# Attention and feed-forward kernel: the order of the work ahead of the first batches is redone, with weights in halves and fifteen value fills over three banks

## What was changed

The loads of Wk and Wq are cut in halves of 8 heads each, and TensorE starts with 12 products of the identity. The first group's G goes to the bank g_ps and the three score banks in place of the banks that A uses, and A, G and W' are interleaved, with the value fills behind the scores of batch 0. The first 15 fills are dealt to steps 0, 1 and 2 as 8, 4 and 3 and go to three banks; "early" fills stand ahead of the step's last three. The rounding of the feed-forward weights moves to step 0, with its last operation on ScalarE. In the cut below several calls for step 0 are put on one line.

```diff
+FIRST_FILLS = ((0, 8), (8, 12), (12, 15))
+
+FIRST_BANKS = (3, 0, 2, 3, 0, 2, 3, 0, 2, 3, 2, 3, 2, 3, 2)
...
+def v_bank(n):
+    return FIRST_BANKS[n] if n < len(FIRST_BANKS) else 3
+
+
+def v_bank_free(n):
+
+    return max((m + 1 for m in range(n) if v_bank(m) == v_bank(n)), default=0)
...
-    ahead = range(V_LEAD + 1) if i == 0 else [V_LEAD]
-    return [(f, (i + a) // TURN) for a in ahead for f in range(V_FILLS)
-            if f * TURN // V_FILLS == (i + a) % TURN]
+    if i < V_LEAD:
+        return [(f, 0) for f in range(*FIRST_FILLS[i])]
+    return [(f, (i + V_LEAD) // TURN) for f in range(V_FILLS) if f * TURN // V_FILLS == (i + V_LEAD) % TURN]
...
         SETUP = (*free_ps, v_ps)
-        WP_BANK = (free_ps[0], free_ps[1], v_ps, free_ps[0])
-
-        wq_loaded = sem("wq_loaded")
-        wk_loaded = sem("wk_loaded")
+        FIRST_G = (g_ps, *(score_ps[:, n, :] for n in range(3)))
...
-            sp.dma_start(wk_raw, wk_d).then_inc(wk_loaded, 16)
-            sp.dma_start(wq_raw, wq_d).then_inc(wq_loaded, 16)
-            load_ctx(0, 0)
+            for half in range(2):
+                hs = slice(half * HEADS // 2, (half + 1) * HEADS // 2)
+                sp.dma_start(wk_raw[:, hs, :], wk_d[:, hs, :]).then_inc(wk_loaded[half], 16)
+                sp.dma_start(wq_raw[:, hs, :], wq_d[:, hs, :]).then_inc(wq_loaded[half], 16)
+                if half == 0:
+                    load_ctx(0, 0)
             load_x(0, 0)
...
@@ ScalarE (act)
...
-            xt_lead(0, g_ps[:, 0:TOKENS], 0)
-            for h in range(HEADS):
-                g_lead(SETUP[h % 4], h, 0, h)
+            def first_g(h0, h1):
+                for h in range(h0, h1):
+                    g_lead(FIRST_G[h % 4], h, 0, h)
 
             def step(i, j, g, turn):
                 k, p, q = j % GROUP, (j // GROUP) % 2, j % 2
-                fills = fills_at(i)
+                early, fills = fills_at(i)[:-3], fills_at(i)[-3:]
...
-                    act.activation(vst[0:rows, n // 2, n % 2 * 512:(n % 2 + 1) * 512], v_ps[0:rows, :], ACT.Copy)\
-                        .then_inc(v_copied, 1)
+                    act.activation(vst[0:rows, n // 2, n % 2 * 512:(n % 2 + 1) * 512], SETUP[v_bank(tv * V_FILLS + f)][0:rows, :],
+                                   ACT.Copy).then_inc(v_copied, 1)
+
+                def copy_early(n):
+                    if n < len(early):
+                        copy_v(*early[n])
...
+                def whole_weights():
+                    act.wait_ge(wf_step, 8)
+                    act.activation(tern[:, :, :], wf_raw, ACT.Copy, bias=-ROUND).then_inc(tern_ready, 1)
...
-                if i == 0:
-                    for c in range(HC):
-                        lead_wp(c)
-                    for f, tv in fills[:4]:
-                        copy_v(f, tv)
-                    fills = fills[4:]
+                if i == 0:
+                    ctx_hi_part(0, 0, 1); lead_at(0); lead_at(1); first_g(0, 4); lead_at(2); lead_at(3)
+                    first_g(4, 8); first_g(8, 12); first_g(12, 16); lead_wp(0)
+                    xt_lead(0, SETUP[3][:, 0:TOKENS], 0); lead_wp(1); ctx_hi_part(1, 1, 1); lead_wp(2); lead_wp(3)
+                copy_early(0)
+                copy_early(1)
+                copy_early(2)
                 copy_ht()
+                copy_early(3)
                 copy_next_g(0)
                 copy_pt(0)
+                copy_early(4)
                 copy_pt(1)
                 copy_next_g(1)
                 copy_pt(2)
...
-                for f, tv in fills[2:]:
-                    copy_v(f, tv)
+                copy_v(*fills[2]) if len(fills) > 2 else None
+                if i == 0:
+                    whole_weights()
@@ VectorE (dve)
-                    dve.tensor_scalar(wf_raw, wf_raw, -ROUND, 1.0, ALU.add, ALU.min).then_inc(wf_step, 1)
-                    dve.wait_ge(wf_step, 8)
-                    dve.tensor_scalar(tern[:, :, :], wf_raw, -1.0, None, ALU.max).then_inc(tern_ready, 1)
+                    dve.tensor_scalar(wf_raw, wf_raw, ROUND + 1.0, ROUND - 1.0, ALU.min, ALU.max).then_inc(wf_step, 1)
...
-                    for c in range(HC):
-                        split_wp(c)
+                if i == 0:
+                    split_at(0); split_at(1); first_g(0, 4); stats_pair(0, 0, 1, 0); stats_pair(0, 0, 1, 2)
+                    split_at(2); first_g(4, 8); split_at(3); first_g(8, 12); first_g(12, 16)
+                    split_xt(0, SETUP[3][:, 0:TOKENS], 0)
...
-                if i < 2:
-                    ternary_weights(i + 1)
+                if i == 0:
+                    split_wp(0); split_wp(1) ... split_wp(2) ... split_wp(3)
                 if scores:
                     s_max(0)
                 if scores:
                     s_max(1)
+                if i == 0:
+                    ternary_weights(0)
                 if scores:
                     s_shift(0)
+                if i == 0:
+                    ternary_weights(1); ternary_weights(2)
...
@@ TensorE (pe)
...
-            pe.wait_ge(wk_loaded, 16)
-            pe.wait_ge(wq_loaded, 16)
...
+            pe.wait_ge(ident_ready, 1)
+            for n in range(12):
+                pe.matmul(g_ps[:, 0:128], ident[:, :], ident[:, :], start=True, stop=True)
+            pe.wait_ge(ident_ready, 2)
...
+            def make_a(c):
+                pe.wait_ge(wk_loaded[c // 2], 16)
+                pe.wait_ge(wq_loaded[c // 2], 16)
+                for n in range(HC):
+                    h = c * HC + n
+                    last = pe.matmul(SETUP[c][0:CTX_DIM, n * DIM:(n + 1) * DIM], wk_raw[:, h, :], wq_raw[:, h, :],
+                                     start=True, stop=True)
+                last.then_inc(a_ready, 1)
+
+            def first_g(h0, h1):
+                if h0 == 0:
+                    pe.wait_ge(ctx_split, 1)
+                pe.wait_ge(at_split, h0 // HC + 1)
+                for h in range(h0, h1):
+                    if h >= 4:
+                        pe.wait_ge(g0_split, h - 3)
+                    make_g(FIRST_G[h % 4], 0, h)
+
+            def first_x():
+                pe.wait_ge(at_split, HC)
+                pe.wait_ge(xn_done, 1)
+                transpose_xn(0, 0, SETUP[3][:, 0:TOKENS])
...
-                        pe.wait_ge(g0_split, HEADS)
-                    if c == 3:
-                        pe.wait_ge(wp_split, 1)
+                    if c < 3:
+                        pe.wait_ge(at_split, c + 1)
+                    else:
+                        pe.wait_ge(xt_split, 1)
...
-                    if tv * V_FILLS + f >= 1:
-                        pe.wait_ge(v_copied, tv * V_FILLS + f)
-                    if tv * V_FILLS + f < HC:
-                        pe.wait_ge(wp_split, max(n + 1, 3))
+                    if v_bank_free(tv * V_FILLS + f) >= 1:
+                        pe.wait_ge(v_copied, v_bank_free(tv * V_FILLS + f))
+                    if tv * V_FILLS + f == 0:
+                        pe.wait_ge(wp_split, HC)
...
+                def average_weights():
+                    pe.wait_ge(wf_summed, 1)
+                    pe.wait_ge(wp_split, 2)
+                    pe.matmul(up_ps[:, 0:3], mean_ones[:, :], wsum[:, :], start=True, stop=True)\
+                        .then_inc(wmean_ready, 1)
...
                         if n == 0:
...
-                            elif i < 2:
-                                pe.wait_ge(wp_split, HC)
+                            else:
+                                pe.wait_ge(v_copied, 8)
...
-                    for c in range(HC):
-                        make_wp(c)
-                    for f, tv in fills[:4]:
-                        make_v(f, tv)
-                    fills = fills[4:]
-                    pe.wait_ge(wf_summed, 1)
-                    pe.matmul(down_ps[:, 0:3], mean_ones[:, :], wsum[:, :], start=True, stop=True)\
-                        .then_inc(wmean_ready, 1)
+                if i == 0:
+                    make_a(0); make_a(1); first_g(0, 4); make_a(2); make_a(3); first_g(4, 8); first_g(8, 12)
+                    make_wp(0); first_g(12, 16); first_x(); make_wp(1); make_wp(2); make_wp(3)
                 make_scores()
+                make_early(0)
+                make_early(1)
+                make_early(2)
+                make_early(3)
+                make_early(4)
                 make_next_g(0)
+                if i == 0:
+                    average_weights()
...
-                for f, tv in fills[2:]:
-                    make_v(f, tv)
+                make_v(*fills[2]) if len(fills) > 2 else None
```

More of the change, by code:

```diff
@@ L173, in build @@
         SETUP = (*free_ps, v_ps)
-        WP_BANK = (free_ps[0], free_ps[1], v_ps, free_ps[0])
-        wq_loaded = sem("wq_loaded")
-        wk_loaded = sem("wk_loaded")
+        FIRST_G = (g_ps, *(score_ps[:, n, :] for n in range(3)))
+        wq_loaded = [sem("wq_loaded0"), sem("wq_loaded1")]
+        wk_loaded = [sem("wk_loaded0"), sem("wk_loaded1")]
```

(179 more changed lines are left out.)

## The program it belongs to

```python
xn = layernorm(x)
q, k, v = split_heads(xn @ Wq), split_heads(ctx @ Wk), split_heads(ctx @ Wv)
attn = softmax(q @ k.T * 64 ** -0.5)
x = x + merge_heads(attn @ v) @ Wo + bo
h = layernorm(x)
gate, up = bitlinear(h, w_gate), bitlinear(h, w_up)
out = x + bitlinear(silu(gate) * up, w_down)
# bitlinear: activations rounded to 8 bits by row, weights to -1, 0, 1 by their mean size
```

## Where the time went without the edit

| | |
|---|---|
| time, median of 3 runs | 716.5 us (715.1 to 716.93) |
| profiled execution, its own time | 714.72 us |
| its span, first to last instruction | 712.9 us |
| TensorE (PE) busy | 666.2 us, 93% |
| VectorE (DVE) busy | 638.3 us, 90% |
| ScalarE (ACT) busy | 554.9 us, 78% |
| GpSimd (POOL) busy | 509.1 us, 71% |
| granted TensorE clock, mean | 0.973 of full speed |

### Profiler output for the unedited kernel

The page is one execution under the profiler, slowest core; times in us unless marked ns, Lnnn a source line. Parts: engine busy times, 40 slices in busy tenths (PEclk is TensorE's granted clock), DMA queues, the critical chain, the costliest instruction groups (busy, mean ns, idle before and its releaser), DMA issues.

```text
span 712.9 us, 14876 instructions
## 1 busy us (share of the span) xinstructions
PE 666.2 (93%) x4578; PEld 575.2 (81%) x4578; DVE 638.3 (90%) x1698; ACT 554.9 (78%) x1321; POOL 509.1 (71%) x794
## 2 busy tenths in 40 slices
PE   5879999999999999999999999999999999999874
PEld 5757888888888888888888888888888888888662
DVE  2655999999999999999999999999999999999994
ACT  2545888888888888888888888988898888888653
POOL 4025877877887788878877787778777877888440
PEclk9778999999999999999999999999999999999996
DMA  7045454655546564555536574555646564555510
GB/s 193 22 120 126 127 150 128 165 139 146 131 118 155 130 177 129 147 128 148 157 99 161 129 191 128 132 131 129 161 123 166 129 161 128 139 132 120 150 52 16
DMA packets 169454, 94.68 MB, mean 133 GB/s; under 512 B 5536, under 2 KB 164896, under 8 KB 169248
## 3 DMA queue, kind: packets, MB, share of 16 engines
q1 hardware_dynamic: 169376, 93.73, 51.5%
HBM read 49.14 MB, written 44.56 MB: 131 GB/s over the span
## 4 chain that ended last, share of the span: by engine, by line
PE 55%; DVE 21%; POOL 12%; issue 7%; ACT 3%; DMA 1%; SPq 0%; DVEq 0%; POOLq 0%; ACTq 0%
PE score_ps L931 11%; PE free_ps L915 6%; POOL prob L402 5%; PE score_ps L953 4%; PE score_ps L957 4%; PE v_ps L893 4%; DVE prob L726 4%; PE score_ps L954 3%; POOL g_lo L395 3%; PE v_ps L895 3%; PE v_ps L894 3%; PE g_ps L839 3%; PE g_ps L840 3%; PE g_ps L841 3%; DVE rowsum L730 2%
## 5 line engine op out<-in xcount | busy, mean ns | idle before, releaser
L395 POOL TENSOR_TENSOR g_lo<-g_full,g_hi 128x308 fp32r<-128x308 f32 x240 | 191.2, 797 | 81.2 <-ACT g_full L503 79.9
L402 POOL TENSOR_TENSOR prob<-prob,rowrcp 128x924 f32<-128x924 f32 (+1 forms) x128 | 163.0, 1274 | 12.8 <-DVE rowrcp L735 12.8
L931 PE MATMUL score_ps<-vp,prob_t 128*128 128x128 f32 (+1 forms) x1280 | 154.6, 276 | 1.9 <-DVE prob L726 1.9
L931 PEld LDWEIGHTS score_ps<-vp,prob_t 128*128 128x128 f32 (+1 forms) x1280 | 148.9, 193 | 2.8 <-DVE prob L726 2.7
L479 ACT ACTIVATE g_hi<-g_ps 128x308 fp32r<-128x308 f32 x240 | 104.8, 437 | 15.7 <-PE g_ps L841 9.8
L511 ACT ACTIVATE vst<-v_ps 122x512 f32<-122x512 f32 (+1 forms) x160 | 99.4, 621 | 17.0 <-PE v_ps L895 15.1
L503 ACT ACTIVATE g_full<-g_ps 128x308 f32<-128x308 f32 x240 | 105.9, 441 | 0.0
L719 DVE TENSOR_REDUCE rowmax<-score_ps 128x12 f32<-128x924 f32 (+1 forms) x128 | 96.0, 792 | 10.5 <-PE score_ps L957 10.5
L730 DVE TENSOR_REDUCE rowsum<-prob 128x12 f32<-128x924 f32 (+1 forms) x128 | 95.2, 784 | 8.6 <-ACT prob L523 8.6
L538 ACT ACTIVATE ht<-free_ps 128x512 bf16<-128x512 bf16 x64 | 38.2, 597 | 83.1 <-PE free_ps L976 83.1
L726 DVE TENSOR_TENSOR prob<-score_ps,rowmax 128x924 f32<-128x924 f32 (+1 forms) x128 | 100.8, 789 | 0.0
(11 more groups left out here) (115 smaller groups left out, 1484.3 us busy)
## 6 DMA issues: line engine op xcount, KB each, us to landing
vp<-vp_dram SPq DMA_DIRECT2D x64, 576.0 KB, 5.2
vp_dram<-vst SPq DMA_DIRECT2D x64, 308.0 KB
vp_dram<-vst SPq DMA_DIRECT2D x32, 256.0 KB
vp_dram<-vst SPq DMA_DIRECT2D x32, 180.0 KB
x_in<-x_dram SPq DMA_DIRECT2D x16, 256.0 KB, 5.1
vp_dram<-vst SPq DMA_DIRECT2D x32, 128.0 KB
out_dram<-out_sb SPq DMA_DIRECT2D x16, 256.0 KB, 4.8
vp<-vp_dram SPq DMA_DIRECT2D x64, 40.0 KB, 5.2
```

The costliest lines, as they stand in the source:

```text
L395: pool.tensor_tensor(lo, g_full[:, n % 2, :].rearrange("p (b k) -> p b k", b=GROUP), hi.bitcast(F32), ALU.subtract).then_inc(g_split, 1)
L402: pool.tensor_tensor(part, part, rowrcp[:, j % 2, h0:h1].unsqueeze(2) .broadcast_to([128, h1 - h0, KEYS]), ALU.mult).then_inc(p_ready, 1)
L931: last = pe.matmul(y_ps, prob_t[0:P_ROWS[c], c, :], vp[0:P_ROWS[c], s, c, :], start=(c == 0), stop=(c == P_CHUNKS - 1))
```

## Forecast, written ahead of the run

The prediction took VectorE's splits and statistics to bound the head, then the store in step 0. Batch 2 17.7 us earlier, less 2 for a copy, gave about 16 us: 716.5 - 16 = 700.5 us, range 695 to 707.

## On the chip

The kernel now needs 2.8% less time.

The changed kernel takes 696.43 us, median of 4 runs (694.26 to 697.97), beside 716.71 us for the kernel before (715.1 to 717.92, 4 runs). The ratio is 0.9716, with a 95% interval of 0.9682 to 0.975: 20.3 us less. The profiled execution took 697.97 us, the longest of the four, and its span is 696.2 us.

The account below looks back on a forecast made before the run.

Parts of the forecast that it names:

- Batch 0's scores near 23 us: In the head: batch 0's scores would start near 23 us, where they started at 40.66 before.
- VectorE's 13 us of splits and statistics: In the head from about 8 us: VectorE's splits and statistics stay on the path, some 13 us.
- Halving the loads saves 2.7 us of waiting: Ahead of the first product: half of the 6.33 us weight transfer is removed, an estimated 2.7 us.
- Step 0 keeps its 16.3 us because of the store: In step 0: ScalarE's fill 4 copy, ahead of batch 0's exponentials, awaits the 4.21 us store; batch 1 at 39 us.
- Two us off for the fill copy that opens step 1: At step 1's start: ScalarE begins with a copy that waits for a store, so 2 us is taken off.
- The way to slower: Steps 0, 1 and 2: ScalarE's copies await full stores, TensorE idles into half clock; 719 us, slower given 0.03.
- 17.7 us at batch 2: At the head's end: batch 2's scores start near 50.5 us instead of 68.2, 17.7 us earlier.

## Looking back

### Why the prediction was right, and where its sum was not

The forecast was 700.5 us with a range of 695 to 707; 696.43 was measured. Direction and place were right: the head alone changed, and what it gained at batch 6 (18.4 us) was still there at the last batch (18.2 us). The mechanism was right in part: the value fills did leave the path ahead of the first scores, but the full clock, which brings about 6 us, has no term in the forecast.

**The main cause.** The changed head keeps TensorE fed from 1.75 us on, and without any gap from 9.83 to 30.5. G, the value weights and the value fills no longer run one after another through a few banks ahead of the first scores, and over this stretch the same engine holds the full clock that the early products and the half loads give it. Three parts were measured, and they come to 19.0 of the 20.3 us. With the first four fills put back ahead of batch 0's scores and all of them in one bank the kernel took 704.05 us, so the new treatment of the fills is worth 7.6; from the second fill on, TensorE lost full clock there too. Without the 12 products of the identity at the start it took 702.31, so the full clock that they give is worth 5.9. With both undone it took 710.58 against 716.04 for the kernel before, so the interleaving, the banks for G, the half loads and the moved weight rounding are worth 5.5 together; how they share it is open. Each size is known to about 2 us: by the ratios to the kernel before, the three are 9.3, 6.4 and 3.7.

**Batch 0's scores near 23 us: measured 23.24, by luck.** The forecast took VectorE's 13 us of splits and statistics from about 8 us as what paces the head, with the products W' in TensorE's gaps. VectorE's first split started at 9.00 us and its last, of x, ended at 21.78, but VectorE was busy for only 10.8 us of these 12.8, and TensorE for all of the time from 9.83 us to the scores. Three of the four products W' found no gap: they took the last 2.8 us ahead of the scores. So TensorE paced the head, even at full clock. The forecast took that clock for granted and gave it no term; it did not speak of the 12 products. At half clock TensorE needs longer still: without the products batch 0's scores started at 34.2 us in the profiled run, and with Wk and Wq loaded whole at 31.08.

**Halving the loads saves 2.7 us of waiting: mis-sized, and of another kind.** A started at 7.16 us in place of 7.98, only 0.8 earlier, since the products held TensorE until then; without them it started at 6.11. With Wk and Wq loaded whole the kernel took 701.88 us, 5.5 more all the same, not through the wait but through the clock: in the 2.09 us gap between products and weights TensorE fell back to half clock and kept it until 25 us. The Trainium skill, on its page "TensorE: Matmul & The Clock Gate" (section "What's actually happening"), says that half clock is the default and that activity releases it. The trace agrees on the default: the first matmuls, the products, came at half clock, 24 records in 5.49 us, 0.23 each where the same shape takes 0.11 at full clock. That activity releases the clock the traces show only with delay: without the 12 products TensorE worked for 31 us without a gap at half clock.

**Step 0 keeps its 16.3 us because of the store: wrong in size and incomplete.** From batch 0's scores to batch 1's it took 14.2 us. ScalarE did wait for the store ahead of its fifth fill copy, for 1.57 us. But VectorE's path ended at the same time: the moved rounding of the feed-forward weights stands between its row maxima and second shift, so a later start of the scores is not absorbed in the wait for the store. With the first four fills put back ahead of batch 0's scores, three banks kept (699.32 us), the scores started 4.35 us later, and 3.9 of that reached batch 1.

**Two us off for the fill copy that opens step 1: not needed.** From batch 1's scores to batch 2's it took 11.9 us, 11.2 before. ScalarE's 2.3 us wait ahead of that copy was for TensorE's fill, not for a store.

**The way to slower: there once, not three times.** The forecast's rival had ScalarE wait for a full store in each of steps 0, 1 and 2, with TensorE idling into half clock each time, for 719 us. In step 0 it happened in part: behind ScalarE's 1.57 us wait TensorE stood idle for 2.12, and batch 1's scores, from 37.41 us, then came at half clock, 462 columns every 0.39 us where batch 0's took 0.21. ScalarE waited for no other store of the fills up to 62 us.

So the forecast's sum, 17.7 us at batch 2 less 2 for the copy, 16 us, stands against 17.4 + 2.1 - 0.6 = 18.9 measured at batch 2 (batch 0's scores, step 0, step 1) and 18.4 at batch 6. The rest to 20.3 lies within the spread: the profiled execution, at 697.97, was the longest of four that range over 3.7 us.

### What to carry to other kernels

Feed an engine whose clock follows its use early, and then leave no gap: filler work ahead of the first data was worth nothing in an order that made TensorE wait again, and 5.9 us in one that did not. When several serial stages stand ahead of a loop, the question is which engine paces the merged stretch, and at which clock; a head priced at full clock needs a row that shows it. Work that is moved off one engine's path can make a second path of equal length elsewhere, so price a wait on all engines of a step before calling it the bound.

### What the runs showed of the hardware

Steady work did not raise TensorE's clock soon: in the changed kernel without its 12 products of the identity TensorE ran from 6.11 to about 37 us without a gap at half clock, and with Wk and Wq loaded whole from 8.11 to about 25. When it rises varies between executions. The kernel that also has its first four fills ahead of the scores and in one bank gives TensorE the same list up to these fills; it started A at 5.87 us and rose at 22.8. The four runs without the products, 699.68 to 708.03 us, would fit such a spread, but only the longest of them has a trace.

The granted clock of the stretches reads 1.00 ahead of the first change on record. In the kernel without the products alone, this stretch (us, busy us of five engines from TensorE to GpSimd, granted clock, DMA share, GB/s) shows it while every 308-column matmul came 0.26 us after the last:

```profile
15.00:20.00 5.00, 5.00 (x21) 4.72 (x20) 2.27 (x8) 2.48 (x5) 3.29 (x4) 1.00 0.29 109
```

So the clock at the start of a kernel is read from the spacing of equal matmuls.
